# Moving the loads, the spreading of the first values and the feed-forward units of a small vision tower on one core

**Trace summary.** One profiled execution on the slowest core, in us unless ns is written; L12 is line 12 of the kernel. 1 busy time (PEld: TensorE's weight loads), 2 busy tenths in 40 slices (PEclk: granted clock), 3 DMA queues, 4 the chain that ended last, 5 costly groups with the idle time before them and its releaser, 6 DMA issues.

```text
span 130.1 us, 3447 instructions
## 1 busy us (share of the span) xinstructions
PE 118.4 (91%) x1338; PEld 90.6 (70%) x1338; DVE 91.9 (71%) x220; ACT 69.3 (53%) x172; POOL 52.1 (40%) x89
## 2 busy tenths in 40 slices
PE   6999999949999889999899999999996997889992
PEld 2567877736776668788578777876784767768870
DVE  3036769475838782977889399979799999476542
ACT  0400135374273338229934973499479977685550
POOL 7046448972202620095141604270063019461930
PEclk9999999999999999999999999999999999999999
DMA  2999900047183010010001001100100013101122
GB/s 73 402 413 415 373 0 5 25 132 290 51 282 140 4 38 16 0 39 20 0 25 31 0 0 26 30 0 3 39 17 0 16 38 102 45 0 43 49 74 81
DMA packets 8726, 10.86 MB, mean 83 GB/s; under 512 B 4292, under 2 KB 5892, under 8 KB 8710
## 3 DMA queue, kind: packets, MB, share of 16 engines
q1 hardware_dynamic: 8130, 9.71, 21.7%
q10 hardware_dynamic: 580, 0.93, 1.9%
HBM read 8.07 MB, written 1.25 MB: 72 GB/s over the span
## 4 chain that ended last, share of the span: by engine, by line
PE 45%; DVE 24%; POOL 9%; issue 9%; DMA 7%; SPq 3%; ACT 1%; ACTq 1%; DVEq 0%; POOLq 0%
PE bank L793 9%; DMA tok<-in_table 5%; PE bank L946 4%; DVE smax L615 4%; PE bank L884 4%; PE bank L916 4%; PE bank L899 3%; PE bank L933 3%; POOL rstd L322 3%; DVE P L620 3%; PE bank L873 3%; SPq L284 3%; DMA Vbd<-Vsb 2%; POOL ve L320 2%; PE bank L814 2%
## 5 line engine op out<-in xcount | busy, mean ns | idle before, releaser
L320 POOL TENSOR_SCALAR ve<-mv 128x1 f32<-128x1 f32 x18 | 5.2, 289 | 59.0 <-DVE mv L642 39.7
L793 PE MATMUL bank<-w_tok,x_sb 128*128 128x256 f32 x108 | 26.8, 390 | 0.3 <-DMA x_sb<-in_xT 0.3
L793 PEld LDWEIGHTS bank<-w_tok,x_sb 128*128 128x128 f32 x108 | 19.8, 192 | 4.4 <-DMA x_sb<-in_xT 1.5
L491 ACT ACTIVATE hid<-s,small 128x128 f32<-128x128 f32 (+2 forms) x44 | 20.4, 525 | 0.1
L615 DVE TENSOR_REDUCE smax<-bank 76x16 f32<-76x608 f32 x16 | 12.5, 779 | 7.9 <-PE bank L873 7.9
L457 ACT ACTIVATE P<-P 76x608 f32<-76x608 f32 x16 | 11.4, 710 | 11.0 <-DVE P L620 10.8
L620 DVE TENSOR_TENSOR P<-bank,smax 76x304 f32<-76x304 f32 x32 | 13.6, 465 | 0.6
L899 PE MATMUL bank<-Vbd,PT 114*38 114x51 f32 (+1 forms) x384 | 11.3, 208 | 2.3 <-DMA Vbd<-Vsb 2.3
L899 PEld LDWEIGHTS bank<-Vbd,PT 114*38 114x38 f32 (+1 forms) x384 | 9.6, 115 | 5.2 <-issue 4.1
L322 POOL TENSOR_TENSOR rstd<-ve,minus_half 128x1 f32<-128x1 f32 x18 | 12.0, 666 | 1.5
L425 ACT ACTIVATE xnT<-bank 128x256 f32<-128x256 f32 (+1 forms) x9 | 3.5, 394 | 14.8 <-PE bank L805 14.8
(11 more groups left out here) (97 smaller groups left out, 233.6 us busy)
## 6 DMA issues: line engine op xcount, KB each, us to landing
x_sb<-in_xT SPq DMA_DIRECT2D x8, 384.0 KB, 5.6
tok<-in_table SPq DMA_DIRECT2D x8, 256.0 KB, 5.9
out<-tok SPq DMA_DIRECT2D x9, 128.0 KB
Vbd<-Vsb SPq DMA_DIRECT2D x32, 30.3 KB
ffn_w<-in_ffn_w SPq DMA_DIRECT2D x1, 768.0 KB, 9.5
w_tok<-in_wT ACTq DMA_DIRECT2D x2, 256.0 KB, 4.2
att_w<-in_att_w SPq DMA_DIRECT2D x1, 448.0 KB, 7.8
x_sb<-in_xT SPq DMA_DIRECT2D x2, 192.0 KB, 4.0
```

Source lines behind the costliest of these rows:

```text
L491: act.activation(hid[:, i % 3, k, 0:n], s[:, i % 3, 0:n], ACT.Relu, bias=fb1[:, k:k + 1], scale=fw1[:, k:k + 1]).then_inc(hid_made, 1)
L793: last = mm(tile_in(dst), x_sb[:, t, k, :], w_tok[:, k, :], start=(k == 0), stop=(k == KC - 1))
```

**Old kernel.**

- median of 3 runs: 132.28 us (131.85 to 133.45)
- the profiled execution, its time: 131.93 us
- the profiled execution, its span: 130.1 us
- TensorE (PE) busy: 118.4 us, 91%
- VectorE (DVE) busy: 91.9 us, 71%
- ScalarE (ACT) busy: 69.3 us, 53%
- GpSimd (POOL) busy: 52.1 us, 40%
- granted TensorE clock: full in every slice

**Reference program.**

```python
# x: (32, 3, 96, 96); 36 patches of 768 numbers and two lead tokens for each image; width 256
h = concat([cls_tok, class_token + pos[0], patches @ W.T + b + pos[1:]])      # (32, 38, 256)
n = layernorm(h)
q, k, v = n @ wq_lat @ wq_heads, n @ wk_lat @ wk_heads, n @ wv_lat @ wv_heads # 16 heads of 16, latent 64
h = h + softmax(causal(q @ k.T / 4)) @ v @ w_proj + b_proj
s = layernorm(h) @ Win + bin_                                                 # 64 columns
u = relu(s[..., None] * W1 + b1)                                              # 64 x 16 rectified units
h = h + ((u * W2).sum(-1) + b2) @ Wout + bout
```

**Modification.** It moves work and adds none. The last third of the patch weights goes from SyncE's queue to ScalarE's, and tile 0 of the table the other way. Tiles 5 and 6 are loaded ahead of the first spreading. The six DMAs of the first spreading come half from SyncE and half from ScalarE, and VectorE copies these values (`keep_v(0)`) before it normalizes tile 3. Patches of tile 2 are embedded in one piece, and the transposes of tile 3 come within the patches of tile 4. ScalarE's rectified units go into other places of the half steps, most of them earlier; VectorE weighs chunks 1 and 2 one half step sooner; GpSimd makes its units of chunk 3 before the statistics of tile 6; and TensorE's sums of chunk 3 begin a half step sooner.

```diff
--- before.py
+++ after.py
@@ -264,23 +264,23 @@
             h = KC // 2
             sp.dma_start(x_sb[:, 0, 0:h], xT[0][:, 0:h]).then_inc(x_in[0], 16)
             sp.dma_start(x_sb[:, 0, h:], xT[0][:, h:]).then_inc(x0b_in, 16)
-            sp.dma_start(w_tok[:, 4:6], wT[:, 4:6]).then_inc(w_in[2], 16)
             sp.dma_start(x_sb[:, 1], xT[1]).then_inc(x_in[1], 16)
+            sp.dma_start(tok[:, 0], table[0]).then_inc(table_in[0], 16)
             sp.dma_start(x_sb[:, 2], xT[2]).then_inc(x_in[2], 16)
             sp.dma_start(tok[:, 1], table[1]).then_inc(table_in[1], 16)
             sp.dma_start(x_sb[:, 3], xT[3]).then_inc(x_in[3], 16)
             sp.dma_start(att_w[:], att_w_in).then_inc(att_w_sem, 16)
             sp.dma_start(tok[:, 2], table[2]).then_inc(table_in[2], 16)
             sp.dma_start(tok[:, 3], table[3]).then_inc(table_in[3], 16)
+            sp.dma_start(x_sb[:, 4], xT[4]).then_inc(x_in[4], 16)
             sp.dma_start(ffn_w[:], ffn_w_in).then_inc(ffn_w_sem, 16)
-            sp.dma_start(x_sb[:, 4], xT[4]).then_inc(x_in[4], 16)
             sp.dma_start(tok[:, 4], table[4]).then_inc(table_in[4], 16)
 
-            def spread_v(q):
+            def spread_v(q, images=range(UI)):
                 sp.wait_ge(V_kept, q + 1)
                 for g in range(S3):
                     n, h = SLOTS[g], g * SLOTS[0]
-                    for b in range(UI):
+                    for b in images:
                         sp.dma_start(Vbd[g * T:(g + 1) * T, q % 2, b::UI, g, 0:n, :].rearrange("p i h d -> p i (h d)"),
                                      Vsb[b * T:(b + 1) * T, q % 2, :, h:h + n, :].rearrange("p i h d -> p i (h d)")
                                      ).then_inc(V_spread[q], 16)
@@ -289,13 +289,17 @@
                 sp.wait_ge(o_made, t + 1)
                 sp.dma_start(out[128 * t:128 * (t + 1)], tok[:, t, 0, :]).then_inc(o_out, 16)
 
-            sp.wait_ge(set_pool, 3)
-            spread_v(0)
-            for t in range(5, NT):
+            def load(t):
                 sp.dma_start(x_sb[:, t], xT[t]).then_inc(x_in[t], 16)
                 sp.dma_start(tok[:, t], table[t]).then_inc(table_in[t], 16)
-                if t == 6:
-                    spread_v(1)
+
+            load(5)
+            load(6)
+            sp.wait_ge(set_pool, 3)
+            spread_v(0, (0,))
+            spread_v(1)
+            load(7)
+            load(8)
             for q in range(2, NG):
                 spread_v(q)
             sp.wait_ge(lead_made, 1)
@@ -397,11 +401,13 @@
                                            ALU.add).then_inc(lead_h2b, 1)
                         add_bout(0)
                     add_bout(u // 2 - 1)
+                if u == 13:
+                    hidden(3)
                 if u in (9, 11, 13, 15):
                     rstd_2((u - 1) // 2)
                     add_bout((u - 1) // 2)
-                if u in (13, 14):
-                    hidden(u - 10)
+                if u == 14:
+                    hidden(4)
 
             for u in range(NU):
                 half(u)
@@ -414,11 +420,20 @@
         def _(act):
             act.dma_start(w_tok[:, 0:2], wT[:, 0:2]).then_inc(w_in[0], 16)
             act.dma_start(w_tok[:, 2:4], wT[:, 2:4]).then_inc(w_in[1], 16)
-            act.dma_start(tok[:, 0], table[0]).then_inc(table_in[0], 16)
+            act.dma_start(w_tok[:, 4:6], wT[:, 4:6]).then_inc(w_in[2], 16)
             act.dma_start(lead[:], lead_in).then_inc(lead_sem, 16)
             act.dma_start(small[:], small_in).then_inc(small_sem, 16)
             act.wait_ge(set_pool, 1)
             act.activation(warm[:], minus_half[0:1, 0:1], ACT.Exp)
+
+            def spread_first(b):
+                act.wait_ge(set_pool, 3)
+                act.wait_ge(V_kept, 1)
+                for g in range(S3):
+                    n, h = SLOTS[g], g * SLOTS[0]
+                    act.dma_start(Vbd[g * T:(g + 1) * T, 0, b::UI, g, 0:n, :].rearrange("p i h d -> p i (h d)"),
+                                  Vsb[b * T:(b + 1) * T, 0, :, h:h + n, :].rearrange("p i h d -> p i (h d)")
+                                  ).then_inc(V_spread[0], 16)
 
             def keep_xnT(t, src=4):
                 act.wait_ge(xnT_done, t + 1)
@@ -495,9 +510,9 @@
                 act.wait_ge(g_done, i - SUMS + 1)
                 act.activation(g[:, chunk_cols(i)], bank[:, src, 0:CN[i]], ACT.Copy).then_inc(gt_made, 1)
 
-            PRE = {6: (0, (1, 2)), 8: (0, (6, 7)), 10: (1, (3, 4)), 12: (2, (0, 1))}
-            POST = {5: (0, (0,)), 6: (0, (3, 4)), 7: (0, (5,)), 8: (1, (0, 1)), 9: (1, (2,)), 10: (1, (5, 6)),
-                    11: (1, (7,)), 15: (4, (0, 1, 2, 3, 4, 5))}
+            MID = {9: (1, (2, 3)), 11: (2, (0, 1, 2)), 12: (2, (5, 6)), 13: (3, (0, 1, 2, 3)), 14: (3, (4, 5))}
+            POST = {4: (0, (0, 1)), 5: (0, (2, 3)), 6: (0, (4, 5)), 7: (0, (6, 7)), 8: (1, (0, 1)), 9: (1, (4, 5, 6)),
+                    10: (1, (7,)), 11: (2, (3, 4)), 12: (2, (7,)), 15: (4, (0, 1, 2, 3, 4, 5))}
             act.wait_ge(small_sem, 16)
             keep_xnT(0, 4)
             keep_xnT(1, 5)
@@ -505,8 +520,9 @@
             keep_xnT(2, 4)
             keep_qk(0)
             keep_lat(1)
+            spread_first(1)
+            exponentials(0)
             keep_xnT(3, 5)
-            exponentials(0)
 
             def half(u):
                 q = u // 2
@@ -517,10 +533,6 @@
                 keep_PT(u)
                 if u > 0 and u not in YFIRST:
                     keep_yT(u - 1)
-                if u in PRE:
-                    hidden(*PRE[u])
-                if u == 14:
-                    hidden(3, range(0, ACT_TO[3]))
                 if u % 2 == 0 and q + 1 < NG:
                     keep_qk(q + 1)
                 if u == 4:
@@ -531,7 +543,8 @@
                     keep_s(2)
                 if u == 13:
                     keep_s(3)
-                    hidden(2, (4, 5, 6, 7))
+                if u in MID:
+                    hidden(*MID[u])
                 if u == 1:
                     keep_xnT(4)
                 if u - 2 in OPENED:
@@ -541,8 +554,6 @@
                 if u == 10:
                     keep_xn2T(4)
                 if u + 1 < NU:
-                    if u == 12:
-                        hidden(2, (2, 3))
                     if u == 14:
                         keep_xn2T(6)
                     exponentials(u + 1)
@@ -705,8 +716,8 @@
                 dve.tensor_scalar(Kz[:, 0, :, :, a, :].rearrange("p c b t -> p (c b) t"),
                                   k_ps.rearrange("p c (b t) -> p (c b) t", t=T), side[:, a:a + 1], None,
                                   ALU.mult).then_inc(K0_kept, 1)
+            keep_v(0)
             normalize1(3)
-            keep_v(0)
             softmax(0)
             add_h(4)
             stats1(4)
@@ -734,8 +745,10 @@
                 if u == 15:
                     residual2(7, 7)
                 weighted_values(u)
+                if u == 13:
+                    result(1, 4)
                 if u == 14:
-                    result(2, 4)
+                    result(2, 7)
                 if u == 2:
                     residual2(0)
                 if u == 0:
@@ -758,12 +771,10 @@
                     dve.wait_ge(lead_h2b, 1)
                     dve.tensor_tensor(lead[:, 0, :], lead_at(4), lead[:, 0, :], ALU.add).then_inc(lead_made, 1)
                     result(0, 4)
-                if u in (10, 11):
-                    weigh(1, u - 10)
-                if u in (12, 13):
-                    weigh(2, u - 12)
-                if u == 12:
-                    result(1, 4)
+                if u in (9, 10):
+                    weigh(1, u - 9)
+                if u in (11, 12):
+                    weigh(2, u - 11)
                 if u == 15:
                     normalize2(7)
 
@@ -970,10 +981,9 @@
             pe.wait_ge(x_in[1], 16)
             patches(1, dst=5)
             pe.wait_ge(x_in[2], 16)
-            patches(2, first, 7)
+            patches(2, dst=7)
             pe.wait_ge(small_sem, 16)
             xn_transposes(0, 4)
-            patches(2, second, 7)
             pe.wait_ge(x_in[3], 16)
             pe.wait_ge(psum_set, 2)
             patches(3, first, 1)
@@ -991,10 +1001,11 @@
             pe.wait_ge(h_made, 4)
             scores(0)
             pe.wait_ge(lat_kept, 6)
-            xn_transposes(3, 5)
             pe.wait_ge(x_in[4], 16)
             pe.wait_ge(xnT_kept, 3)
-            patches(4)
+            patches(4, first)
+            xn_transposes(3, 5)
+            patches(4, second)
             pe.wait_ge(set_pool, 4)
 
             def half(u):
@@ -1018,10 +1029,9 @@
                 if u == 13:
                     ffn_in(3)
                 if u == 15:
-                    pe.wait_ge(V_kept, NG)
-                    project(7, 7)
                     pe.wait_ge(o_made, 3)
                     ffn_out(3, 2, 4)
+                    project(7, 7)
                 if u + 1 < NU:
```

(13 more changed lines are left out.)

**After the run.** Change in run time: -1.0%.

The changed kernel took 130.78 us (median of 4, 130.47 to 131.16) against 132.07 us (median of 4, 131.85 to 133.45): a ratio of 0.990, 95% interval 0.985 to 0.995, so a real gain of 1.3 us that is smaller than 2%. In some executions the granted TensorE clock sinks and the time is longer; where a time is given at full clock, these are left out. Fifteen further executions of the kernel before at full clock have a median of 131.86 us (131.55 to 132.69); by them the gain is 1.1 us. The profiled execution took 130.93 us with a span of 129.1 us, 1.0 us less than before, at full TensorE clock in every slice.

A forecast was written before the change was run, and what follows sets the result against it. TensorE, busy 118.4 of 130.1 us, was taken to bound most of the span, leaving only idle stretches to win: 132.28 - 1.68 (first attend) - 0.8 (95 to 110 us) = 129.8 us, range 128.4 to 131.6.

The forecast's parts named there:

- the larger term: At the first attend: its whole 1.68 us wait for the spread values goes, and no more.
- the smaller one: In the stretch from 95 to 110 us: 0.8 us won of 2.10 us open on TensorE.
- The step that failed: First spreading: copy about 1 us earlier, issues about 1.9 us less, so values land before TensorE is free at 27.36.
- The new order of the first loads: At the start: patch tile 1 comes sooner and the last weights later, counted as zero.
- The second stretch: From 95 to 110 us: weighing sooner relieves VectorE and GpSimd's 0.44 us wait ends, 0.8 us in all.
- The other side: Half steps 9, 11 to 14: units delay exponentials 0.6 us each, giving 133.6 us; chance of slower 0.04.

**Why the prediction held as a whole and missed in its steps.**

The forecast was 129.8 us, within 128.4 to 131.6, and the kernel took 130.78. The direction and the range were right; the gain came out at 1.3 us instead of 2.5, and by another split than the forecast gave: the larger term, 1.68 us at the first attend, brought nothing, and the smaller one, 0.8 us in the half steps, brought all of it. That the time fell inside the range is in part luck, as the one was too large and the other too small.

**The main cause of the gain.** It lies wholly in the half steps, and there in TensorE's idle stretches. With only the units, the weighing and the sums changed, the kernel took 130.65 to 130.99 us at full clock, as much as with the whole change (130.78); with only the loads, the first spreading and the patch order changed it took 131.85 us, a ratio of 0.9995 with an interval of 0.9977 to 1.0013. Within the half steps three things work together:

- ScalarE made rectified units ahead of its copies of queries and keys. TensorE's next products, `values`, write the memory banks that these copies read, so they waited, 0.55 us in half step 6, 0.25 in half step 10 and 1.13 in half step 12. With the units behind the copies the waits are 0.18, none and 0.40 us. This move alone, in the kernel before, gave 131.53 us against 131.86 at full clock (the recorded ratio is 0.995, 0.9915 to 0.9989) and a span 0.2 us shorter.
- VectorE's weighing of the units comes a half step sooner. With only the copies moved, the 1.13 us wait became 0.40 for the copies and 0.78 for VectorE's `y`, the attention result that TensorE transposes next; in the changed kernel that second wait is 0.30. Of this difference 0.47 us is one normalization on VectorE, 0.47 us long instead of 0.94, which no longer runs beside an addition on GpSimd. With the weighing late again in the changed kernel, the normalization was as short, the wait for `y` was 0.65 us and the time 131.37 us.
- The sums of chunk 3 begin in half step 13, where TensorE waited 0.28 us for `y` and then 0.65 us for the spreading, and GpSimd's units are ready, so its 0.44 us wait is gone. With this undone in the changed kernel, the time was 131.29 us.

These last two times are medians of four executions, whose intervals against the kernel before overlap the changed kernel's. Their executions, 131.19 to 131.48 and 131.21 to 131.42 us, all lie above the changed kernel's 130.47 to 131.16, but they were not taken beside it. From the first attend to the last result their traces are 0.3 and 0.5 us longer. The shares don't add up exactly, as each wait that goes uncovers the next.

**The step that failed: "the last values should land near 26 instead of 28.9", and so "all of the 1.68 us goes".** This was about the six small transfers that spread the first values, which the first attend waits for. VectorE did copy the values sooner, and the last issue ended near 24.5 instead of 26.6 us, but they landed at the same time: the first attend began at 28.98 instead of 29.04. The forecast took the 2.90 us from the last issue to its landing as a fixed cost. It was the rest of a backlog, and with the issues done earlier it became 5.03 us. Each transfer has 38 rows. In the changed kernel two queues issued them and they were moved at 35 to 38 GB/s from 25 to 28 us, about 2.4 DMA engines' worth of 16; in the kernel before one queue issued them and it was 35 to 40 GB/s. In the changed kernel the six took from 23.4 to 28.6 us. With 36 rows each, 5% fewer bytes, in an otherwise equal kernel, the engines were through at 25.8 us, the first attend began at 27.72 with no wait, and the kernel took 130.09 us with a span of 128.1 instead of 129.1. So about 1 us won at the start lasts to the end, and the change did not act on what bound it. That kernel leaves out two keys of each of the first four images; a kernel that moves all 38 rows as fast was not tried, nor was one queue with 36 rows. By the Trainium skill, "DMA: Bandwidth & Descriptors", the section "Why a DMA increments its semaphore by 16 and not by 1", a transfer runs on the largest number of engines up to 16 that divides the slowest dimension of both sides: 2 for 38 rows and 12 for 36. The packet counts agree with it: 468 for six transfers of 38 rows in two runs each (456 runs and 6 x 2), and 504 for six of 36 (432 and 6 x 12). By the Trainium skill, "DMA: Bandwidth & Descriptors", the section "Issuing engines are not separate DMA queues", a second issuing engine saves only issue time. The traces agree: the last issue ended 2.1 us sooner and the first attend began 0.06 us sooner.

**The new order of the first loads, counted as zero.** Together with the new order of the patches it did cost something: TensorE reached the first transposes of probabilities at 25.61 instead of 24.92 us. One part is seen, a wait of 0.33 us at 16.27 for VectorE's normalized tile 1, which the kernel before does not have; how the rest divides was not tried. The 0.69 us was hidden in the wait for the spreading, 0.94 us afterwards instead of 1.68, since it lies ahead of a landing that hardly moved.

**The second stretch, taken as 0.8 us.** The mechanism was named in part: GpSimd's 0.44 us wait went, and VectorE's relief was needed. The size was too small, because the forecast looked only at 95 to 110 us and at VectorE, and did not see in ScalarE's list what `values` waits for. It also took the stretch before 95 us to have little room on TensorE, where that wait of 0.55 us stood at 63.57. By the last attend the gain was 1.45 us. Half step 6 won 0.38 us, which went again at half step 9, where VectorE now weighs ahead of normalizing tile 8 and TensorE waits 0.51 us for it; half steps 10, 12 and 14 won 0.32, 0.46 and 0.70. Another 0.45 us was given back between the last attend and the end. There the projection of tile 7, on which the statistics and the last transposes hang, was put behind the output of tile 3 and began at 112.14 instead of 113.08, a gain of 0.94 us only. The last result begins 14.52 us behind this projection in the kernel before and 14.46 in the changed one, and 14.45 to 14.52 in the six others, so the end hangs on it; putting the projection first again was not tried.

**The other side: units that delay the exponentials.** The forecast feared 0.6 us in each of five half steps from units that stand ahead of the exponentials. It did not happen. Behind the units of half steps 11 to 14 ScalarE still waited 0.25 to 0.90 us for VectorE's differences before each exponential, and in half step 9 the exponential began at 82.21, when VectorE had just ended at 82.18. The units fell into time in which ScalarE had nothing else to do.

**What to carry to other kernels.**

Before splitting small transfers over queues, see whether the engines that move them are few and busy: a steady low rate and a low busy share, with a time from the last issue to the landing that grows by what the issuing saves, is a backlog, not a latency, and another row count can be worth more than another queue. On an engine that is not the bottleneck, work that fills its gaps belongs behind, not ahead of, the copies that free a buffer for the bottleneck. When such a wait is taken away, look at the next engine in the same step, as the gain is kept only if that one has been relieved as well.

**What the runs showed of the hardware that was not expected.**

Six transfers of 38 rows, with runs of 408 and 272 bytes between two places in SBUF, took about 5 us at 35 to 38 GB/s; the same with 36 rows took 2.6 us (23.2 to 25.8). The wide loads at the start of this kernel move at 401 to 431 GB/s with the busy share at 1.0 to 1.1 (8 to 13 us). Leaving out two rows of 38 was worth 1.0 us of the span.

VectorE's normalization of a tile (`xn`, 128x256) took 0.93 to 0.99 us where one of GpSimd's additions to `tok` or `lead` began up to 0.3 us ahead of it, and 0.45 to 0.55 us elsewhere, in all eight traces. At 97.83 us in the kernel with only the copies moved it took 0.94 us, and at 97.77 in the changed kernel 0.47. No run moved one addition alone, so the cause is not shown.
